# Where the keys, values and their halves of every second segment are made, and where the output transposes stand, in a sparse-attention kernel on eight Trainium2 cores

## The chip, the cores and the metric

The kernel runs on all 8 NeuronCores of one Trainium2 chip. The cores share nothing: each computes 2 of the 16 images. The time is the device time of the slowest core in microseconds, and lower is better. The engines are called as in the profile: PE (TensorE matmuls), PEld (its weight loads), DVE (VectorE), ACT (ScalarE), POOL (GpSimd), SP (SyncE, which only starts DMAs here).

## The reference

Input is x, 16 images of 128 channels x 32 x 32, float32, so 1024 tokens of 128 channels per image. Three blocks follow each other, each with a residual:

1. A convolutional attention of 1x1 convolutions with batch norm (group norm ahead of it). It is done before the part that is changed.
2. Four layers of sparse attention with 8 heads of 32 channels, on layer-normed tokens; behind the second and the fourth layer there is a feed-forward block (FFN: 128 to 256, leaky ReLU, back to 128).
3. A mixture of 8 experts, of which each token takes its best 2.

One attention layer, cut to what is computed:

```python
kc, vc = kb.mean(3), vb.mean(3)            # blocks of 4 tokens: 256 per image
pc = msoftmax(q @ kc * scale, cmask)       # token by block, causal
oc = pc @ vc
top = top_k(where(not_own, pc, -1), 1)     # the best block that is not the token's own
sf = q @ keys(own block, top block) * scale
of = msoftmax(sf, pos <= t) @ values(own block, top block)
ow = softmax over the token itself and the one before it
o  = g[0] * oc + g[1] * of + g[2] * ow
x  = x + o @ Wo
```

For each token and head the kernel thus has to find one block and fetch that block's 4 keys and 4 values.

## The kernel before

**Segments, steps, units.** The attention part is a row of 16 segments: 4 layers x 2 images x 2 halves (G = 2). A segment is 512 tokens, held as 4 tiles (R = 4) of 128 tokens, token 4n + r in tile r. Segment k has g = k % 2: a *first segment* (g = 0) sees the 128 blocks of its own half, a *second segment* (g = 1) those of both halves, in two chunks. A unit is one tile and 4 of the 8 heads (CH = 2), so a segment has PER = 8 units, and there are 128. Every engine walks over the same steps s, with q = s % 8 the step within the segment. "Step -2 of segment k" is step 6 of segment k-1.

**One step.** PE transposes the exponentials of unit s (L1397) per chunk and in between computes the scores of unit s+1 (L1326, mask L1333); multiplies the block probabilities with the block values (`pv`, L1412); fetches the chosen keys and values of unit s-1 with a product of a one-hot matrix and all keys and values (`gather`, L1341); and forms the one-hot matrix of unit s (`hot`, L1420). ACT, in its order, copies `e_blk` out of PSUM (L1168), takes the exponentials of unit s+1 (L1136, two entries for each of 4 heads, after DVE's `neg_max`, L1777), copies `pv_t`, `v_sel` (L1197) and `hot` (L1203). DVE marks the candidates (`hot0`, L1786), takes the maxima of the next scores, sums the output terms of a tile (L1849) on odd steps, multiplies queries with chosen keys (`prod`, L1794) and sums them (L1800). POOL multiplies values with weights (L999, L1562) and makes the small products of weights, and gates the sums (L1625); DVE's reciprocals (L1836) wait for these.

**Projections between the steps.** All that is done once per segment is cut into jobs and hung into the steps at four places: before the step's work (0), after the transposes and scores (1), after `pv` (2), at the end (3). `HEAD` (L799) lists the jobs that prepare segment k, as (step relative to the segment's start, place): `ht` (transposed norm), `qt` (queries), `kc` and `vc` (block means of keys and values), `qk r` (queries and keys of tile r by token), `vg r` (values and gates of tile r). `TAIL` (L798) lists those that finish the segment before: `ot` (transposes of the output, L1281), `wo` (product with Wo, L1286) and, with an FFN, `fht`, `ff1` twice, `ff2`. PE makes the product, ACT evacuates it at the same place of its own order (`wo` and `ff2` are added by DVE). All these products, and `pvt`, `e`, `pv` and `hot`, share four PSUM banks in turn: PE waits until the bank's product of four places earlier has been evacuated (L1234).

**Exact fetching, whole or in halves.** The gather must return float32 keys and values unchanged. The kernel has two ways. *Whole*: one float32 product per head and chunk with `kv` itself (L1360). *Halves*: ACT writes the high half of `kv` in a shorter format (`high`, L1122, operation L1129, 128 x 1024), DVE subtracts it to get the low half (`low_part`, L1023, operation L1026), and PE makes one product with each (L1365). High and low are each made for heads 0 to 3 and 4 to 7, one after the other. `WHOLE_UNITS` (L1011) says how many units of a segment gather their own chunk whole: 4 in a first and 2 in a second segment. The chunk of the half before is always gathered by halves. High halves are made in steps 1 and 2 of every segment (L1169), low halves in steps 4 and 5 of a first and 2 and 3 of a second segment (L2001).

**Products that nobody reads.** Ahead of `ot`, PE waits for the sum of the last output terms of the segment (`o_tok`, DVE L1849, which in turn needs POOL's terms). Before this wait it issues 6 or 10 bf16 products of 512 columns into the bank that `ot` overwrites (`keep_warm`, L1306; `WARM`, L1009): 6 when a first, 10 when a second segment is being finished.

After step 127 a list, `FINISH`, orders the last tail and the experts.

## Time and profile before

| what | us |
|---|---|
| median of 3 runs | 1137.21 |
| lowest and highest | 1135.55, 1144.97 |
| the profiled execution: span of its slowest core (core 5), first to last instruction | 1134.2 |
| spans of the eight cores | 1125.8 to 1134.2 |

The profile is of one execution. Its span leaves out what lies before the first and after the last instruction. The slowest core's trace is the one read here. The attention steps take about 920 us of it: the first unit's transposes start at 103.6 us and the last unit's end near 1035 us. Granted clock 1.00 is 2.4 GHz and 0.50 is 1.2 GHz.

### The profile page before, as it was taken

To read this page: it belongs to the slowest core of one execution; us is meant where nothing else is said; L and a number is where in the kernel's file an instruction comes from. 1 tells how busy PE (TensorE), PEld (TensorE's weight loads), DVE (VectorE), ACT (ScalarE), POOL (GpSimd) and SP (SyncE) were. 2 spreads that over 40 slices of the span, in tenths; PEclk is the share of its full clock that TensorE was granted. 3 is DMA by queue.
4 is the path that set the end of the run, shared out by engine and by line. 5 is a ranking of instruction groups with operands and counts; after the bars stand their busy time and mean duration, and the time that the engine had idled before them with its cause. 6 is when DMAs were issued, how large, how long until landed. Compare 5 with 4: busy or idle time off the path is not lost.

```text
span 1134.2 us, 22780 instructions; the slowest of 8 cores (1125.8 to 1134.2 us)
## 1 busy us (share of the span) xinstructions
PE 1052.4 (93%) x7524; PEld 729.8 (64%) x7524; DVE 872.6 (77%) x1801; ACT 756.6 (67%) x2365; POOL 681.0 (60%) x1072
## 2 busy tenths in 40 slices
PE   4988999999999999889998999999999998998898
PEld 2755566766676677567766676667666765665676
DVE  4363778797878887878877887888788876788786
ACT  2345687868786868667776777787768775864343
POOL 2112557586758684958676767685768677576310
PEclk9989999999999999999998999999999998998999
DMA  4000000000000000000000000000000000001000
GB/s 128 1 19 28 1 10 2 11 1 11 1 10 1 30 1 11 1 11 1 7 5 6 25 2 11 5 7 2 10 6 6 2 10 1 30 1 56 1 19 20
DMA packets 8034, 14.53 MB, mean 13 GB/s; under 512 B 1208, under 2 KB 3968, under 8 KB 7792
## 3 DMA queue, kind: packets, MB, share of 16 engines
q1 hardware_dynamic: 7920, 13.08, 3.6%
q8 instruction: 63, 1.03, 0.4%
q14 instruction: 51, 0.42, 0.1%
HBM read 6.80 MB, written 2.10 MB: 8 GB/s over the span
## 4 chain that ended last, share of the span: by engine, by line
PE 39%; DVE 30%; ACT 15%; POOL 9%; issue 7%; DMA 1%; SPq 0%; DVEq 0%; POOLq 0%; ACTq 0%
ACT e_tok L1136 7%; PE ps L1365 6%; DVE neg_max L1777 5%; PE ps L1326 4%; PE ps L1397 4%; DVE hot L1786 3%; DVE prod L1794 3%; DVE lg L1800 3%; DVE o_tok L1849 2%; POOL own_prod L1517 2%; DVE kv_part L1026 2%; ACT v_sel L1197 2%; PE ps L1412 2%; PE ps L1490 2%; DVE lg L1856 2%
## 5 line engine op out<-in xcount | busy, mean ns | idle before, releaser
L1136 ACT ACTIVATE e_tok<-ps,neg_max 128x128 f32<-128x128 f32 (+1 forms) x384 | 156.5, 423 | 102.8 <-DVE neg_max L1777 102.8
L1365 PE MATMUL ps<-kv_part,hot 128*128 128x256 f32 x1152 | 188.4, 306 | 0.0
L1365 PEld LDWEIGHTS ps<-kv_part,hot 128*128 128x128 f32 x1152 | 155.2, 190 | 18.2 <-issue 10.4
L1326 PE MATMUL ps<-k_mean,big_a 32*128 32x256 f32 (+1 forms) x1024 | 153.8, 376 | 4.0 <-ACT e_tok L1136 3.4
L1794 DVE TENSOR_TENSOR prod<-ps,qs 128x512 f32<-128x512 f32 x128 | 87.7, 685 | 81.9 <-ACT v_sel L1197 81.4
L999 POOL TENSOR_TENSOR terms<-v_sel,pt 128x512 f32<-128x512 f32 x126 | 146.9, 1226 | 4.9
L1849 DVE TENSOR_REDUCE o_tok<-terms 128x256 f32<-128x1792 f32 (+1 forms) x64 | 141.2, 2207 | 1.1 <-POOL terms L1553 1.1
L1786 DVE TENSOR_SCALAR hot<-e_blk,e_top 128x512 bf16<-128x512 f32 x192 | 100.9, 534 | 36.9 <-ACT e_blk L1073 34.4
L1073 ACT ACTIVATE e_blk<-ps 128x512 f32<-128x512 f32 x192 | 116.5, 633 | 18.2 <-PE ps L1397 17.1
L1397 PE MATMUL ps<-const,e_tok 128*128 128x128 f32 x768 | 123.9, 284 | 0.9 <-ACT hot L1073 0.3
L1326 PEld LDWEIGHTS ps<-k_mean,big_a 32*128 32x128 f32 x1024 | 77.2, 184 | 53.4 <-issue 41.0
L1073 ACT ACTIVATE hot<-ps 128x512 fp32r<-128x512 f32 x192 | 111.2, 626 | 0.0
L1517 POOL TENSOR_TENSOR own_prod<-qs,kv 128x256 f32<-128x256 f32 (+1 forms) x64 | 105.7, 1662 | 5.8 <-ACT kv L1073 5.8
L1397 PEld LDWEIGHTS ps<-const,e_tok 128*128 128x128 f32 x768 | 84.1, 141 | 37.3 <-ACT hot L1073 13.9
L1360 PE MATMUL ps<-kv,hot 128*128 128x256 f32 x384 | 102.9, 391 | 0.0
L1197 ACT ACTIVATE v_sel<-ps 128x512 f32<-128x512 f32 x128 | 79.3, 620 | 21.5 <-PE ps L1365 13.2
L1777 DVE TENSOR_REDUCE neg_max<-ps 128x4 f32<-128x512 f32 (+1 forms) x96 | 90.9, 947 | 0.8 <-PE ps L1333 0.7
L1800 DVE TENSOR_REDUCE lg<-prod 128x16 f32<-128x512 f32 x128 | 87.8, 686 | 4.4
L1562 POOL TENSOR_TENSOR terms<-kv,pt 128x256 f32<-128x256 f32 (+1 forms) x64 | 89.6, 1401 | 0.1
L1625 POOL TENSOR_TENSOR sums<-sums,gates 128x24 f32<-128x24 f32 x64 | 15.0, 235 | 112.7 <-DVE sums L1826 111.7
L1136 ACT ACTIVATE e_tok<-ps,neg_last 128x256 f32<-128x256 f32 (+1 forms) x128 | 52.1, 421 | 41.8 <-DVE neg_last L1777 41.8
L1136 ACT ACTIVATION_READ_ACCUMULATOR e_tok<-ps,neg_max 128x1 f32 x384 | 79.6, 207 | 0.0
(241 smaller groups left out, 2306.2 us busy)
## 6 DMA issues: line engine op xcount, KB each, us to landing
kv_prev<-kv SPq DMA_DIRECT2D x16, 254.0 KB
w<-nsa_w SPq DMA_DIRECT2D x1, 1050.0 KB
w<-nsa_w SPq DMA_DIRECT2D x2, 525.0 KB, 3.7
kv<-x SPq DMA_DIRECT2D x2, 512.0 KB, 7.0
x_store<-v_sel SPq DMA_DIRECT2D x2, 512.0 KB, 2.6
qs<-x_store SPq DMA_DIRECT2D x2, 512.0 KB, 3.2
own_prod<-moe_w SPq DMA_DIRECT2D x2, 512.0 KB, 4.8
out<-kv SPq DMA_DIRECT2D x4, 256.0 KB, 2.0
```

The source lines that it names most:

```text
L999: return engine.tensor_tensor(terms[:, u // CH % 2, a * P:(a + 1) * P, 0:R].rearrange("p (h d) j -> p h j d", h=HC), v_sel[:, u % VSLOTS, ...
L1073: ins = nc.scalar.activation(dst, src, func, **kw)
L1136: nc.scalar.activation(e_tok[:, s % 2, h, 0:n], score(s, h), ACT.Exp, bias=max_of(s)[:, h:h + 1], accum_out=sums[:, t, 0, a * HC + h:a * H ...
L1326: last = nc.tensor.matmul(score(u, h), qT[rows, a, t * P:(t + 1) * P], k_mean[rows, seg // G % 2, a, 0:n], start=pair == 0, stop=False)
L1365: last = nc.tensor.matmul(dst, one, kv_part[:, c, part, a * HC + h, :], start=(c == 0 and part == 0), stop=(c == g and part == PARTS - 1))
L1397: last = nc.tensor.transpose(dst[:, h * P:(h + 1) * P], e_tok[:, s % 2, h, c * P:(c + 1) * P], ident)
L1517: nc.gpsimd.tensor_tensor(own_prod[:, slot:slot + n].rearrange("p j (h d) -> p j h d", h=H), q, keys, ALU.mult).then_inc(own_mul, 1)
L1777: nc.vector.tensor_reduce(max_of(u).rearrange("p (k b) -> p k b", k=PAIRS), scores(u), AX.X, ALU.max, negate=True).then_inc(negmax_ready, 1)
L1786: nc.vector.tensor_scalar(hot0[:, c, :], chunks(e_blk, u)[:, c, :], e_top[:, 0:1], None, ALU.is_ge).then_inc(hot0_ready, 1)
L1794: nc.vector.tensor_tensor(prod[:, u % 2], gathers[:, :, :, 0, :], q.unsqueeze(2).broadcast_to([P, HC, R, DH]), ALU.mult).then_inc(kdot_rea ...
L1800: nc.vector.tensor_reduce(lg[:, t, a * HC:(a + 1) * HC, R:2 * R], prod[:, u % 2], AX.X, ALU.add).then_inc(sel_ready, 1)
L1849: nc.vector.tensor_reduce(o_tok[:, r, :], terms[:, tile % 2, :, 0:terms_count(tile)], AX.X, ALU.add).then_inc(o_ready, 1)
```

## The change

1. The second segments get a list of their own (`SECOND_HEAD`). The first segments keep the old one. In the new one qk 0, qk 3 and qk 1 are made in step -2, and vg 3, vg 0, qk 2, vg 1 and vg 2 in step -1; nothing is left in step 0, where qk 2, vg 1 and vg 2 stood.
2. `WHOLE_UNITS` of a second segment becomes 0: all its gathers go by halves, 16 products per unit instead of 8 + 4.
3. High halves of a second segment are made at the very end of steps -1 and 0 on ACT, behind place 3, instead of in steps 1 and 2 ahead of place 1. Low halves are made in steps 0 and 1 on DVE instead of 2 and 3. First segments keep theirs (`LOW_STEP` takes over what `WHOLE_UNITS` said of them).
4. `ot` moves in all segments from place 0 to place 1 of step 4, behind the transposes of the exponentials and the next scores, and ACT's copies of it from ahead of `pvt` and `e_blk` to behind them.
5. `keep_warm` is no longer called: 8 x 6 + 8 x 10 = 128 products fewer.

```diff
-        TAIL = ((4, 0), (4, 2), (6, 1), (6, 3), (7, 1), (7, 3))
-        HEAD = (((-4, 3), "ht"), ((-3, 1), "qt 0"), ((-3, 2), "qt 1"), ((-2, 2), "kc"), ((-2, 2), "qk 0"),
-                ((-2, 3), "qk 3"), ((-1, 1), "vg 3"), ((-1, 2), "vc"), ((-1, 2), "qk 1"), ((-1, 3), "vg 0"), ((0, 1), "qk 2"),
-                ((0, 2), "vg 1"), ((0, 3), "vg 2"))
+        TAIL = ((4, 1), (4, 2), (6, 1), (6, 3), (7, 1), (7, 3))
+        FIRST_HEAD = ...
+        SECOND_HEAD = (((-4, 3), "ht"), ((-3, 1), "qt 0"), ((-3, 2), "qt 1"), ((-2, 1), "qk 0"), ((-2, 2), "kc"), ((-2, 2), "qk 3"),
+                        ((-2, 3), "qk 1"), ((-1, 1), "vg 3"), ((-1, 1), "vg 0"), ((-1, 2), "vc"), ((-1, 2), "qk 2"), ((-1, 3), "vg 1"),
+                        ((-1, 3), "vg 2"))
+        HEADS = (FIRST_HEAD, SECOND_HEAD)
...
-            for (n, place), job in HEAD:
+            for (n, place), job in HEADS[k % G]:
...
-        WARM = (6, 10)
-        WHOLE_UNITS = (2 * CH, CH)
+        WHOLE_UNITS = (2 * CH, 0)
+        LOW_STEP = (2 * CH, 0)
...
-                        if now and q in (1, 2):
+                        if now and g == 0 and q in (1, 2):
                             high(seg, q - 1)
...
                         evacuate_all(s, 3)
+                        if now and q in (0, PER - 1) and (s + 1) // PER % G == 1:
+                            high((s + 1) // PER, (q + 1) % PER)
...
-                            if n == 0:
-                                keep_warm(bank, WARM[g])
...
-                            if WHOLE_UNITS[seg % G] <= q < WHOLE_UNITS[seg % G] + CH:
-                                low_part(dve, nc.vector, seg, q - WHOLE_UNITS[seg % G], low_ready)
+                            if LOW_STEP[seg % G] <= q < LOW_STEP[seg % G] + CH:
+                                low_part(dve, nc.vector, seg, q - LOW_STEP[seg % G], low_ready)
```

## Rows read from the trace of the kernel before

**Rows 1.** The page: busy time (share of the span) xinstructions, and the chain's shares by engine.

```profile
...
PE 1052.4 (93%) x7524; PEld 729.8 (64%) x7524; DVE 872.6 (77%) x1801; ACT 756.6 (67%) x2365; POOL 681.0 (60%) x1072
...
PE 39%; DVE 30%; ACT 15%; POOL 9%; issue 7%; DMA 1%; SPq 0%; DVEq 0%; POOLq 0%; ACTq 0%
...
```

**Rows 2.** Stretches, steps of segment 3: us, busy (x) of each engine, PEclk.

```profile
...
263.17:270.46 7.29, 6.92 (x55) 4.49 (x54) 4.03 (x8) 6.17 (x24) 4.94 (x8) 1.00 0.07 26
270.46:277.39 6.93, 6.93 (x57) 4.87 (x56) 6.30 (x9) 6.12 (x19) 4.54 (x8) 1.00 0.03 9
...
284.10:292.75 8.65, 8.60 (x70) 5.68 (x68) 8.54 (x13) 6.09 (x20) 8.57 (x12) 1.00 0.01 2
292.75:300.98 8.23, 8.23 (x74) 6.46 (x75) 6.58 (x18) 5.29 (x16) 6.55 (x10) 1.00 0.00 1
...
```

**Rows 3.** Chain of waits, steps 2 to 4 of segment 3: start us, us, what.

```profile
...
281.56 1.13 DVE kv_part L1026
...
289.25 1.56 ACT e_tok L1136 x7
...
291.73 0.98 ACT hot L1073 x2
...
292.75 0.66 PE ps L1397 x4
...
```

**Rows 4.** Timeline of ACT, segment 3: start us, us, what, xcount [idle before].

```profile
...
271.57 0.46 ACT L1073 ACTIVATE kv<-ps 128x256 f32<-128x256 f32 x1
...
271.90 1.18 ACT L1073 ACTIVATE e_blk<-ps 128x512 f32<-128x512 f32 x2
272.86 1.17 ACT L1129 ACTIVATE kv_part<-kv 128x1024 fp32r<-128x1024 f32 x1
274.84 0.47 ACT L1136 ACTIVATE e_tok<-ps,neg_max 128x256 f32<-128x256 f32 x1 [0.81 <-DVE neg_max L1777]
...
```

**Rows 5.** Timeline of DVE, segment 3.

```profile
...
270.81 0.69 DVE L1794 TENSOR_TENSOR prod<-ps,qs 128x512 f32<-128x512 f32 x1 [3.11 <-ACT v_sel L1197]
...
277.61 0.69 DVE L1794 TENSOR_TENSOR prod<-ps,qs 128x512 f32<-128x512 f32 x1 [0.27 <-ACT v_sel L1197]
...
291.22 1.39 DVE L1026 TENSOR_TENSOR kv_part<-kv,kv_part 128x1024 fp32r<-128x1024 f32 x1
...
294.52 0.30 DVE L1836 RECIPROCAL inverse<-sums 128x24 f32<-128x24 f32 x1 [0.37 <-POOL sums L1625]
...
```

**Rows 6.** Timeline of POOL, segment 3: beside the low half.

```profile
...
281.51 3.17 POOL L999 TENSOR_TENSOR terms<-v_sel,pt 128x512 f32<-128x512 f32 x2
...
```

**Rows 7.** Timeline of POOL, segment 8: the same products alone.

```profile
...
579.16 2.15 POOL L999 TENSOR_TENSOR terms<-v_sel,pt 128x512 f32<-128x512 f32 x2
...
```

**Rows 8.** Timeline of PE, steps 1 to 3 of segment 3.

```profile
...
273.74 0.51 PE L1365 MATMUL ps<-kv_part,hot 128*128 128x256 f32 x2
...
276.52 0.38 PE L1424 MATMUL ps<-hot,trib 128*128 128x512 bf16 x1
...
287.37 2.17 PE L1365 MATMUL ps<-kv_part,hot 128*128 128x256 f32 x16
...
290.05 1.46 PE L1309 MATMUL ps<-maskb,identb 128*128 128x512 bf16 x6
291.36 1.09 PE L1281 MATMUL ps<-const,o_tok 128*128 128x128 f32 x8
...
```

**Rows 9.** Timeline of ACT, segment 7, step 0.

```profile
...
500.25 0.60 ACT L1073 ACTIVATE e_blk<-ps 128x512 f32<-128x512 f32 x1 [0.62 <-PE ps L1397]
...
```

**Rows 10.** Timeline of PE, segment 8, step 3.

```profile
...
584.39 2.32 PE L1309 MATMUL ps<-maskb,identb 128*128 128x512 bf16 x10
...
```

**Rows 11.** Timeline of DVE, segment 8, the end of step 3.

```profile
...
591.64 0.30 DVE L1836 RECIPROCAL inverse<-sums 128x24 f32<-128x24 f32 x1 [3.02 <-POOL sums L1625]
...
```

**Rows 12.** Stretches, segment 8, steps 5 and 6.

```profile
...
599.80:603.20 3.40, 2.24 (x18) 1.38 (x17) 3.40 (x3) 3.40 (x15) 3.30 (x5) 1.00 0.00 0
603.20:610.00 6.80, 6.05 (x31) 4.73 (x29) 3.66 (x8) 1.80 (x7) 6.14 (x9) 0.50 0.01 2
...
```

More of the change, by code:

```diff
@@ L794, in at @@
             JOBS.setdefault(place, []).extend(jobs)
-        TAIL = ((4, 0), (4, 2), (6, 1), (6, 3), (7, 1), (7, 3))
-        HEAD = (((-4, 3), "ht"), ((-3, 1), "qt 0"), ((-3, 2), "qt 1"), ((-2, 2), "kc"), ((-2, 2), "qk 0"),
-                ((-2, 3), "qk 3"), ((-1, 1), "vg 3"), ((-1, 2), "vc"), ((-1, 2), "qk 1"), ((-1, 3), "vg 0"), ((0, 1), "qk 2"),
-                ((0, 2), "vg 1"), ((0, 3), "vg 2"))
+        TAIL = ((4, 1), (4, 2), (6, 1), (6, 3), (7, 1), (7, 3))
+        FIRST_HEAD = (((-4, 3), "ht"), ((-3, 1), "qt 0"), ((-3, 2), "qt 1"), ((-2, 2), "kc"), ((-2, 2), "qk 0"),
+                      ((-2, 3), "qk 3"), ((-1, 1), "vg 3"), ((-1, 2), "vc"), ((-1, 2), "qk 1"), ((-1, 3), "vg 0"), ((0, 1), "qk 2"),
+                      ((0, 2), "vg 1"), ((0, 3), "vg 2"))
+        SECOND_HEAD = (((-4, 3), "ht"), ((-3, 1), "qt 0"), ((-3, 2), "qt 1"), ((-2, 1), "qk 0"), ((-2, 2), "kc"), ((-2, 2), "qk 3"),
+                        ((-2, 3), "qk 1"), ((-1, 1), "vg 3"), ((-1, 1), "vg 0"), ((-1, 2), "vc"), ((-1, 2), "qk 2"), ((-1, 3), "vg 1"),
+                        ((-1, 3), "vg 2"))
+        HEADS = (FIRST_HEAD, SECOND_HEAD)
         def jobs_at(u, place):
```

## The prediction

> **What bounds the kernel now.** I read the page first. TensorE (PE) is busy 93% of the span, but the chain that ended last is on PE for only 39% of it; VectorE (DVE) has 30% and ScalarE (ACT) 15% [rows 1]. A PE that looks full is thus often not what the next step waits for. The reader is to see that split, and then ask at which steps each engine holds the chain.
>
> The change mostly touches steps 0 to 3 of the eight second segments, so I cut segment 3 into steps at the first transpose of the exponentials (L1397). Steps 0, 1, 3 and 4 take 7.29, 6.93, 8.65 and 8.23 us; PE is busy for all of it but 0.37 us of step 0 and 0.05 us of step 3 [rows 2]. By this view alone each PE instruction removed is time gained. The chain of waits says otherwise: it runs over DVE and ACT (`kv_part`, exponentials, `hot`) until the transposes at 292.75, and from there over PE alone [rows 3]. So steps 0 to 3 are a loop of dependences on ACT and DVE that PE only just keeps up with; step 4 and those behind it are PE's own. In a first segment (segment 8) step 3 ends otherwise: DVE sits idle for 3.02 us, until GpSimd (POOL) delivers the gated sums [rows 11].
>
> The loop, in ACT's order: four exponentials, `pv_t`, `v_sel`, two `hot` copies, [key/value copies], two `e_blk` copies, then DVE's `candidates` and `largest`, then the next four exponentials. Whatever is put between `hot` and `e_blk` lengthens the step; what stands behind `e_blk` is free as long as ACT waits there. Today both high halves stand behind it: after the one at 272.86 ACT still waits 0.81 us for `neg_max` [rows 4].
>
> **The change, part by part, on segment 3.**
>
> *Copies and high halves.* At the end of step -1 ACT now evacuates vg 1 and vg 2 where it had vg 0 (one such pair takes 0.33: 271.57 to 271.90), then runs the first high half, then `e_blk`. The half lasts 1.17 in the row and overlaps its neighbours by some 0.1, so I take 1.0 [rows 4]. That is +1.3 on the exponentials of step 1. Bounds: 0, if ACT would have waited anyway, and 0.33 + 1.17 + 0.2 for a wait on its own last copy = 1.7. I take 1.3, since ACT comes to `e_blk` without an idle gap in these rows: 271.57, 271.90. At step 0, vg 1 and vg 2 are gone (-0.66), but the second high half stands ahead of `e_blk` (+1.0): +0.35, in all +1.65 when the exponentials of step 2 begin. qk 2 moves from step 0 to -1 and qk 0 and 1 one place earlier, into places ahead of exponentials for which ACT waits: 0 on ACT; PE has +0.65 and +0.94 us in steps -2 and -1, and each has more idle than that except behind an FFN tail.
>
> *Low halves.* DVE's two subtractions move from steps 2 and 3 to steps 0 and 1. In step 0 one fits in DVE's 3.11 us of idle: 0 (up to 0.3). In step 1 it stands ahead of `prod`, where only 0.27 plus 0.12 us is free [rows 5]: 1.13 [rows 3] less 0.39 is +0.75, and the reciprocals behind it are at +2.4. The candidates of step 2 stand behind them; they had some 0.3 us to spare, so the exponentials of step 3 are at +2.1. In step 2 DVE then lacks its 1.13, but `prod` meets a `v_sel` that is now late (0.5): -0.65, so the exponentials of step 4 are at +1.4. In step 3 the 1.39 us half [rows 5] is gone, ahead of work that PE does not wait for.
>
> *Whole gathers.* A gather with the whole product takes PE 2.78 us (273.74 to 276.52), one of 16 halves 2.0 (the row's 2.17 less the overlap) [rows 8]: -0.77 in each of steps 1 and 2, and 1.6 us of qk 2, vg 1 and vg 2 leave step 0. But PE does not end those steps' waits, so I count it at nothing. What covers it is the loop above; without that cover it would be worth 3.1 us.
>
> *Output transposes and unread products.* Six products (290.05 to 291.36, 1.31 us) go, and the eight transposes (0.93 apart from the next work) move behind the first transposes and scores of step 4 [rows 8]. The exponentials of step 4 end at 290.81 [rows 3], yet PE starts step 4 at 292.75: 1.9 us late. At +1.4 it would start at 292.3, so 0.45 earlier. Step 4 is PE's own, and now holds 8.23 + 0.93 us; `wo` also waits for two ACT copies that begin only after `e_blk` (0.2). So 9.35 us, and step 5 begins at 301.65 where it was 300.98: +0.65. From there PE does what it did, up to the gather of step 0 of the next segment.
>
> POOL decides the candidates of step 4: DVE waited 0.37 us for it at 294.52 [rows 5]. Its work follows the reciprocals (+2.4), but its two products took 3.17 us beside the low half [rows 6] and 2.15 alone [rows 7]: -1.0, and a little from the second half; it delivers at +0.8, some 4 us before PE's step 4 needs `hot`. It is next in line, not the bound. The Trainium skill (SBUF — State Buffer, section SBUF: two separate sides) says that whichever of a VectorE operation with two SBUF inputs and a GpSimd operation starts first holds the pair, and the other is fully blocked. The trace agrees nearly: 1.02 us lost to a half of 1.13. By that rule the half moved into step 0 can itself be held there by POOL's products, for up to 1 us, and 0.2 of it would show behind `v_sel`: 8 x 0.2 = 1.6 us more than my sum.
>
> *First segments.* Their ten products (2.3 us [rows 10]) and the later transposes let PE reach step 5 some 0.4 us earlier. Nothing comes of it: DVE is held by POOL until 591.64 [rows 11] and then works without a gap through step 5. 0 (bounds -0.4 and +2.7, see the clock). In the last tail the products fill a wait for `o_tok`: 0.
>
> *Behind an FFN tail* (second segments 7, 9 and 15) step 0 waits for PE, not ACT: before the second `e_blk` ACT idles 0.62 us [rows 9], and more before the first. The 1.3 of the first part shrinks to 0.1; everything behind is 1.2 earlier: +0.65 - 1.2 = -0.55.
>
> **Sum.** Five second segments at +0.65 = +3.3 (1, 3, 5, 11, 13), three at -0.55 = -1.7, eight first segments at 0: +1.6. The profiled span is 1134.2 us, 3.0 below the median of the runs (1137.2), which holds the launch and the spread of executions; the sum is within one segment's working and so carries over: 1137.2 + 1.6 = 1138.8, say 1139 us. Each second segment's number can be off by 1.2 either way (five terms, each with a bound of some 0.5): 10 us in all, so 1129 to 1149 for this case.
>
> **Rivals.**
> 1. *PE was the bound after all* in steps 0 to 3. For it: the 93%, and steps with no idle PE. Against: the chain. Then steps 0 to 3 fall to the loop without extras, about 6.6 us each (step 1's 6.93 less the 0.33 of vg 2): 26.4 against 29.6 (263.17 to 292.75 [rows 2]), and step 4 takes 0.93 more. That is -2.3 per second segment, -18 in all: 1137 - 18 = 1119 us. If even the loop gives way, PE's own sum holds, 0.37 + 1.6 + 0.77 + 0.77 + 1.31 = 4.8 per second segment, -38: 1099 us. I take 1116 for it, near the first. It needs the high halves to cost nothing.
> 2. *The clock.* The products kept PE at work while it waited for `o_tok`. In segment 8, PE waited 1.16 and 0.75 us in the stretch from 599.8; then the granted clock fell from 1.00 to 0.50, from 2.4 to 1.2 GHz, for 6.8 us [rows 12]. Without its ten products PE waits about 1.8 us at the end of step 3 of a first segment, with light work before and behind. If the clock falls there, `wo` and the gather, 3.7 us at 2.4 GHz, take up to 3.5 more; 0.4 plus 0.4 of slack come off, so up to 2.7, and 2 on average over seven first segments: +14, 1139 + 14 = 1153 us. It decides from the point where `prod` of step 3 waits for the gather. Against: waits of 1.7 us elsewhere in first segments had no fall.
> 3. *ACT's order costs more*: the first high half also waits for the copy just before it, and the halves collide with POOL's products in all segments; +2.3 per second segment, +18, 1155 us.
> 4. *It does not do what it says*: the wait for `o_tok` stays on PE, one place later. Then step 4 does not start 0.45 us earlier: 8 x 0.45 = 3.6 on top of the sum, 1142 us, inside the forecast's own range.
>
> **How the numbers follow.** Forecast with rival 4: 0.52; rival 1: 0.18; rival 2: 0.18; rival 3: 0.12. About 1% is what a measurement of this kernel tells from no change. Of the forecast 0.44 is within 1%, 0.04 on each side; of rival 1 0.16 is faster; of rival 2 and rival 3 together 0.22 is slower and 0.08 within; the rest is within. So faster 0.20, same 0.54, slower 0.26. The range reaches from 1116 (the half of rival 1 below it left out, 0.09) to 1156 (the upper part of rivals 2 and 3 left out, 0.1).
>
> **What would show it.** Right: step 0 and step 1 of a second segment lengthen (to about 7.5 and 7.4), ACT's `kv_part` stands directly ahead of `e_blk`, PE shows idle of about 1 us in steps 0 and 1, step 3 shortens by a microsecond or more and step 4 grows to 9.3; POOL's products take 2.1. The clock stays at 1.00 in step 4 of first segments. Wrong: if steps 0 to 3 of a second segment sum to 27 us or less, rival 1; if PEclk shows 0.5 in steps 3 and 4 of first segments and these lengthen, rival 2; if the steps sum to over 31, rival 3.

## The result, and the profile after

The changed kernel takes 1172.3 us against 1136.4 us for the one before, a ratio of 1.031 with a 95% interval of 1.024 to 1.038: slower, and above the forecast range. Times below are given by such ratios, times 1136.4. The ratios leave out executions in which one die (four cores) ran longer at a lower granted clock; the profiled one of e9_pool_waits is of this kind, so it is read on core 0, of the other die.

The profiled execution has a span of 1170.4 us on its slowest core, again core 5. The page, with the group of VectorE's candidate marks, first after the change, then that group before it:

```profile
...
PE 1047.5 (90%) x7396; PEld 732.1 (63%) x7396; DVE 889.9 (76%) x1801; ACT 758.4 (65%) x2365; POOL 672.3 (57%) x1072
...
PE 44%; DVE 25%; ACT 15%; issue 7%; POOL 7%; DMA 1%; SPq 0%; DVEq 0%; ACTq 0%; POOLq 0%
...
L1790 DVE TENSOR_SCALAR hot<-e_blk,e_top 128x512 bf16<-128x512 f32 x192 | 116.6, 623 | 50.3 <-ACT e_blk L1077 48.1
...
```

```profile
...
L1786 DVE TENSOR_SCALAR hot<-e_blk,e_top 128x512 bf16<-128x512 f32 x192 | 100.9, 534 | 36.9 <-ACT e_blk L1073 34.4
...
```

Against [rows 1] TensorE has 128 products fewer and is busy 5 us less, while the span is 36 us longer. The group to stop at is the candidate marks (`hot0`, below just marks): the same 192 instructions take 16 us more. No part of the change touches them.

The steps of segment 3, the same places as in [rows 2], now steps 0, 1, 2, 3 and 4 (us, busy (x) of PE, PEld, DVE, ACT, POOL, then PEclk):

```profile
...
267.21:275.49 8.28, 5.43 (x45) 3.20 (x46) 5.91 (x7) 5.03 (x18) 6.66 (x8) 1.00 0.07 25
275.49:284.50 9.01, 6.46 (x56) 4.35 (x56) 7.72 (x9) 5.99 (x19) 3.64 (x6) 1.00 0.00 0
284.50:290.94 6.44, 6.11 (x56) 4.07 (x54) 6.21 (x14) 4.54 (x16) 3.80 (x10) 1.00 0.01 3
290.94:298.07 7.13, 6.38 (x56) 4.34 (x56) 6.52 (x8) 4.97 (x18) 7.05 (x11) 1.00 0.00 0
298.07:307.41 9.34, 9.08 (x84) 7.30 (x83) 6.75 (x19) 6.67 (x19) 7.13 (x11) 1.00 0.01 3
...
```

Steps 0 and 1 grew from 7.29 and 6.93 to 8.28 and 9.01 us, with TensorE idle for 2.9 and 2.6 us of them. Step 3 fell from 8.65 to 7.13, and step 4 grew from 8.23 to 9.34. The clock is 1.00 in all of them, so this segment shows the dependences alone. Step -1, which [rows 2] doesn't have, grew by 1.23 too.

Added up on core 5 by the same cuts, after less before: step -1 of the second segments +9.4 us; their steps 0 to 4 +6.4, +19.2, -3.2, -12.8 and +8.9 us; steps 3 to 6 of the first segments +6.7. That is +34.6. The attention part starts 0.85 earlier, and from the start of its last step to the end the span takes 2.45 longer, which gives the 36.2 between the spans.

ScalarE in segment 3, beside [rows 4]:

```profile
...
267.58 0.29 ACT L1077 ACTIVATE gates<-ps 128x24 f32<-128x24 f32 x1
267.95 1.06 ACT L1133 ACTIVATE kv_part<-kv 128x1024 fp32r<-128x1024 f32 x1
...
269.18 1.08 ACT L1077 ACTIVATE e_blk<-ps 128x512 f32<-128x512 f32 x2
273.42 0.47 ACT L1140 ACTIVATE e_tok<-ps,neg_max 128x256 f32<-128x256 f32 x1 [3.16 <-DVE neg_max L1781]
...
276.92 1.10 ACT L1133 ACTIVATE kv_part<-kv 128x1024 fp32r<-128x1024 f32 x1
277.87 1.13 ACT L1077 ACTIVATE e_blk<-ps 128x512 f32<-128x512 f32 x2
...
```

The half stands directly ahead of `e_blk`, and it begins only when the last copy ahead of it has ended (267.87). Behind `e_blk` ScalarE now waits 3.16 us for `neg_max`, where [rows 4] had 0.81. ScalarE isn't late: it waits for VectorE. VectorE before the change, in steps 0 and 1:

```profile
...
265.57 1.00 DVE L1786 TENSOR_SCALAR hot<-e_blk,e_top 128x512 bf16<-128x512 f32 x2
...
272.70 0.97 DVE L1786 TENSOR_SCALAR hot<-e_blk,e_top 128x512 bf16<-128x512 f32 x2
...
```

and after it:

```profile
...
269.88 1.07 DVE L1790 TENSOR_SCALAR hot<-e_blk,e_top 128x512 bf16<-128x512 f32 x1 [1.55 <-ACT e_blk L1077]
...
270.86 1.40 DVE L1790 TENSOR_SCALAR hot<-e_blk,e_top 128x512 bf16<-128x512 f32 x1
...
278.62 0.80 DVE L1790 TENSOR_SCALAR hot<-e_blk,e_top 128x512 bf16<-128x512 f32 x1 [0.53 <-ACT e_blk L1077]
...
279.34 1.50 DVE L1790 TENSOR_SCALAR hot<-e_blk,e_top 128x512 bf16<-128x512 f32 x1
...
```

The pairs took 1.00 and 0.97 us. After, each of the four marks has a row, and they sum to 2.38 and 2.23 us with their overlap taken off. GpSimd before:

```profile
...
267.12 2.14 POOL L999 TENSOR_TENSOR terms<-v_sel,pt 128x512 f32<-128x512 f32 x2
...
273.30 2.20 POOL L1517 TENSOR_TENSOR own_prod<-qs,kv 128x256 f32<-128x256 f32 x2
...
```

and after, beside those four marks, the last row answering to [rows 6]:

```profile
...
269.54 1.12 POOL L1003 TENSOR_TENSOR terms<-v_sel,pt 128x512 f32<-128x512 f32 x1
...
270.54 1.44 POOL L1003 TENSOR_TENSOR terms<-v_sel,pt 128x512 f32<-128x512 f32 x1
...
271.83 1.85 POOL L1566 TENSOR_TENSOR terms<-kv,pt 128x768 f32<-128x768 f32 x1
...
278.41 0.72 POOL L1521 TENSOR_TENSOR own_prod<-qs,kv 128x256 f32<-128x256 f32 x1
...
279.10 1.47 POOL L1521 TENSOR_TENSOR own_prod<-qs,kv 128x512 f32<-128x512 f32 x1
...
280.52 0.92 POOL L1521 TENSOR_TENSOR own_prod<-qs,kv_prev 128x256 f32<-128x256 f32 x1
...
289.12 1.16 POOL L1003 TENSOR_TENSOR terms<-v_sel,pt 128x512 f32<-128x512 f32 x1
...
```

Before, both pairs of marks (265.57 and 272.70) begin ahead of GpSimd's long products (267.12 and 273.30). After, the first mark is at 269.88, behind a product that began at 269.54, and in step 1 at 278.62, behind one from 278.41. Add start and duration row by row: the products end at 270.66, 271.98, 279.13 and 280.57, the marks at 270.95, 272.26, 279.42 and 280.84, each 0.27 to 0.29 us behind the product it met. And each next product, which starts beside a mark, is longer for it. Read so, the two engines take turns. The chain of waits runs over such a mark:

```profile
...
270.86 1.40 DVE hot L1790
...
```

TensorE, beside [rows 3] and [rows 8]:

```profile
...
267.21 0.66 PE L1401 MATMUL ps<-const,e_tok 128*128 128x128 f32 x4 [0.63 <-ACT hot L1077]
...
275.49 0.63 PE L1401 MATMUL ps<-const,e_tok 128*128 128x128 f32 x4 [2.50 <-ACT e_tok L1140]
...
290.94 0.63 PE L1401 MATMUL ps<-const,e_tok 128*128 128x128 f32 x4 [0.33 <-ACT e_tok L1140]
...
300.68 1.04 PE L1285 MATMUL ps<-const,o_tok 128*128 128x128 f32 x8
...
```

It waits 0.63 us at the first transposes (for a bank that holds `hot`), 2.50 at those of step 1, and 0.33 at those of step 3, while `ot` stands at 300.68 behind `score`, as the change says.

In first segments the outcome depends on the clock. Segment 10, steps 3 and 4, before:

```profile
...
699.98:708.72 8.74, 7.89 (x53) 4.80 (x52) 8.39 (x14) 5.14 (x18) 8.66 (x13) 1.00 0.01 3
708.72:715.20 6.48, 6.48 (x53) 5.11 (x51) 5.05 (x15) 3.63 (x14) 5.90 (x9) 1.00 0.00 0
...
```

and segments 2 and 10 after:

```profile
...
231.52:238.70 7.18, 4.83 (x36) 3.02 (x34) 7.04 (x13) 3.85 (x16) 7.10 (x11) 1.00 0.00 0
238.70:246.56 7.86, 7.39 (x62) 6.01 (x60) 6.21 (x17) 4.93 (x16) 7.28 (x11) 1.00 0.01 2
...
```

```profile
...
719.89:727.06 7.17, 4.82 (x35) 3.01 (x33) 7.03 (x13) 3.83 (x16) 7.09 (x11) 1.00 0.00 1
727.06:736.08 9.02, 8.83 (x61) 7.11 (x59) 6.73 (x18) 5.04 (x16) 8.44 (x13) 0.81 0.01 2
...
```

15.22 us became 15.04 in segment 2, where the clock held. In segment 10 they are 16.19: step 4 has a mean granted clock of 0.81, 3.4 us of it at 1.2 GHz. Ahead of it TensorE waits 1.9 us for `pv_t` in step 3.

### The profile page after: what moved, and what is told of

The parts are those of the page before. It is cut to its first block, busy times and chain, and to the rows that moved or that the text cites. A ratio compares the mean times of both kernels' runs of the same rounds, so it can differ in the third digit from the quotient of the medians.

```text
span 1170.4 us, 22540 instructions; the slowest of 8 cores (1159.4 to 1170.4 us)
## 1 busy us (share of the span) xinstructions
PE 1047.5 (90%) x7396; PEld 732.1 (63%) x7396; DVE 889.9 (76%) x1801; ACT 758.4 (65%) x2365; POOL 672.3 (57%) x1072
## 4 chain that ended last, share of the span: by engine, by line
PE 44%; DVE 25%; ACT 15%; issue 7%; POOL 7%; DMA 1%; SPq 0%; DVEq 0%; ACTq 0%; POOLq 0%
PE ps L1369 7%; ACT e_tok L1140 6%; PE ps L1330 5%; DVE neg_max L1781 5%; PE ps L1401 4%; DVE hot L1790 4%; DVE prod L1798 3%; DVE o_tok L1853 3%; PE ps L1290 2%; DVE lg L1804 2%; PE ps L1494 2%; ACT v_sel L1201 2%; PE ps L1280 2%; PE ps L1416 2%; PE ps L1481 1%
## 5 line engine op out<-in xcount | busy, mean ns | idle before, releaser
L1369 PE MATMUL ps<-kv_part,hot 128*128 128x256 f32 x1280 | 195.2, 306 | 0.0
L1369 PEld LDWEIGHTS ps<-kv_part,hot 128*128 128x128 f32 x1280 | 172.1, 200 | 17.6 <-issue 13.3
L1330 PE MATMUL ps<-k_mean,big_a 32*128 32x256 f32 (+1 forms) x1024 | 159.6, 389 | 4.0 <-ACT e_tok L1140 3.4
L1790 DVE TENSOR_SCALAR hot<-e_blk,e_top 128x512 bf16<-128x512 f32 x192 | 116.6, 623 | 50.3 <-ACT e_blk L1077 48.1
L1401 PE MATMUL ps<-const,e_tok 128*128 128x128 f32 x768 | 127.2, 290 | 26.3 <-ACT e_tok L1140 21.6
L1003 POOL TENSOR_TENSOR terms<-v_sel,pt 128x512 f32<-128x512 f32 x126 | 138.9, 1163 | 4.9
L1330 PEld LDWEIGHTS ps<-k_mean,big_a 32*128 32x128 f32 x1024 | 79.8, 190 | 55.1 <-issue 42.6
L1521 POOL TENSOR_TENSOR own_prod<-qs,kv 128x256 f32<-128x256 f32 (+1 forms) x64 | 102.3, 1608 | 5.8 <-ACT kv L1077 5.8
L1428 PE MATMUL ps<-hot,trib 128*128 128x512 bf16 x192 | 74.5, 388 | 5.0 <-DVE hot L1790 4.9
L1591 POOL TENSOR_TENSOR ls<-lg,smax 128x64 f32<-128x64 f32 x64 | 21.3, 332 | 96.3 <-DVE smax L1826 80.8
```

What stands on the lines that cost most here:

```text
L1003: return engine.tensor_tensor(terms[:, u // CH % 2, a * P:(a + 1) * P, 0:R].rearrange("p (h d) j -> p h j d", h=HC), v_sel[:, u % VSLOTS, ...
L1330: last = nc.tensor.matmul(score(u, h), qT[rows, a, t * P:(t + 1) * P], k_mean[rows, seg // G % 2, a, 0:n], start=pair == 0, stop=False)
L1369: last = nc.tensor.matmul(dst, one, kv_part[:, c, part, a * HC + h, :], start=(c == 0 and part == 0), stop=(c == g and part == PARTS - 1))
L1401: last = nc.tensor.transpose(dst[:, h * P:(h + 1) * P], e_tok[:, s % 2, h, c * P:(c + 1) * P], ident)
L1790: nc.vector.tensor_scalar(hot0[:, c, :], chunks(e_blk, u)[:, c, :], e_top[:, 0:1], None, ALU.is_ge).then_inc(hot0_ready, 1)
```

## The experiments

Each ratio is to runs of the kernel before on the same chip.

| kernel | ratio, 95% interval | us above before |
|---|---|---|
| after | 1.0310 [1.0244, 1.0377] | 35.2 |
| e1_high_behind | 1.0137 [1.0095, 1.0179] | 15.6 |
| e2_warm_back | 1.0262 [1.0221, 1.0303] | 29.8 |
| e3_both | 1.0084 [1.0055, 1.0113] | 9.5 |
| e4_only_unwarm | 1.0223 [1.0182, 1.0263] | 25.3 |
| e5_only_list | 1.0185 [1.0162, 1.0209] | 21.0 |
| e6_pad_long | 1.0220 [1.0192, 1.0248] | 25.0 |
| e7_pad_short | 1.0060 [1.0039, 1.0081] | 6.8 |
| e8_late_ot | 1.0048 [1.0032, 1.0063] | 5.5 |
| e9_pool_waits | 1.0126 [1.0058, 1.0194] | 14.3 |
| e10_keep_step1 | 1.0060 [1.0031, 1.0089] | 6.8 |
| e11_keep_waits | 0.9986 [0.9961, 1.0010] | -1.6 |
| e12_before_waits | 0.9996 [0.9976, 1.0016] | -0.5 |

**e1_high_behind, e2_warm_back, e3_both.** From the changed kernel: the high halves of second segments behind `e_blk` again, in steps 0 and 1; the unread products and the early `ot` back; and both.

```diff
+                        if now and g == 1 and q in (0, 1):
+                            high(seg, q)
...
-                        if now and q in (0, PER - 1) and (s + 1) // PER % G == 1:
-                            high((s + 1) // PER, (q + 1) % PER)
```

```diff
-        TAIL = ((4, 1), (4, 2), (6, 1), (6, 3), (7, 1), (7, 3))
+        TAIL = ((4, 0), (4, 2), (6, 1), (6, 3), (7, 1), (7, 3))
+        WARM = (6, 10)
...
+                            if n == 0:
+                                keep_warm(bank, WARM[g])
```

> The changed kernel with the high halves of second segments made in steps 0 and 1, behind the e_blk copies, instead of at the ends of steps -1 and 0. Theory A (the halves stand ahead of e_blk, so DVE's marks of the candidates come later and fall into POOL's products, which hold them up): most of the 3.6 us per second segment come back, 8 x 2.5 to 3 = 20 to 26 us, so 1146 to 1152 us, and the two marks of step 0 take about 1 us together again instead of 2.4. Theory B (the clock, since the unread products are gone): no more than 5 us come back, 1167 us or more. Theory C (the low half ahead of prod in step 1 is the cost): at most 10 us come back, 1162 us.

> The changed kernel with the unread products and the output transposes back at place 0 of step 4; all else as changed. Theory A: only the first segments' loss comes back (about 1 us in six of them) and second segments lose the 0.9 us that the earlier start of step 4 gave them: 1163 to 1172 us, with the granted clock still falling in step 1 of second segments. Theory B: the clock stays up in all attention steps and 20 us or more come back, 1150 us or less.

> Both edits together: what stays of the change is the new list of jobs, low halves in steps 0 and 1, and no whole gathers. Theory A: 1136 to 1146 us, near the kernel before. Theory C: 1155 us or more, since the low half still stands ahead of prod in step 1.

The first edit gives back 19.6 us of 35.2, the second 5.4 (less than the two intervals can tell from nothing), both 25.7. All three came out inside the range of their theory A. In e1_high_behind step 0 is at -0.05 and step 1 at +0.16 where the clock holds, where the changed kernel had +0.98 and +2.1. The two marks of these steps there take 1.67 and 1.09 us in the mean of the eight second segments (their durations added), against 2.65 and 2.27 in the changed kernel (before: 1.39 and 0.97). So the place of the halves matters, yet 1.5 us of copies ahead of `e_blk` don't explain 3.1 us per segment. Step 0's marks did not come back to the 1 us that was expected; e5_only_list shows why. What is left of e3_both is step -1 (+1.24), and step 1 of three segments of core 5, where the clock is low for 10.2 us: TensorE idles 2.0 us in step 0 of segment 3, the first row, and step 1, the second, takes 10.74 us where it was 6.93:

```profile
...
262.99:270.22 7.23, 5.21 (x46) 3.18 (x46) 6.18 (x7) 5.04 (x19) 5.88 (x8) 1.00 0.07 27
270.22:280.96 10.74, 10.74 (x56) 7.31 (x57) 8.72 (x12) 6.87 (x21) 4.58 (x8) 0.52 0.01 3
...
```

**e4_only_unwarm.** From the kernel before: only the unread products go, `ot` stays at place 0.

```diff
-                            if n == 0:
-                                keep_warm(bank, WARM[g])
```

> The kernel before without its unread products, nothing else changed (the output transposes stay at place 0). Theory A: first segments lose about 1 us each where the clock falls, second ones gain up to 1 us in step 3, since PE then starts step 4 earlier: 1132 to 1145 us. Theory B: 1160 us or more, with the clock falling in most segments.

This edit alone costs 25 us, far above theory A. Steps 1 to 6 of second segments don't change on any core (within 0.04 us); theory B, with falls of the clock in most segments, holds for the first ones only. There steps 3 and 4 together lose 1.6 us where the clock is low in them for 3.4 us, 3.1 for 6.8 and 4.1 to 4.7 for 10.2, shown here for segment 2 on core 3:

```profile
...
223.46:233.65 10.19, 7.09 (x44) 5.02 (x42) 8.44 (x15) 5.65 (x19) 10.02 (x14) 0.80 0.00 0
233.65:242.89 9.24, 9.24 (x54) 7.23 (x52) 6.29 (x15) 3.24 (x12) 6.03 (x9) 0.66 0.01 2
...
```

10.2 us of these 19.4 are at 1.2 GHz. The products are worth some 25 us with `ot` at place 0. In the changed kernel, with `ot` behind the next scores, losing them costs far less: e1_high_behind (no products, late `ot`) less e3_both (products, early `ot`) is 6 us.

**e5_only_list.** From the kernel before: only the second segments' list.

```diff
-            for (n, place), job in HEAD:
+            for (n, place), job in HEADS[k % G]:
```

> The kernel before with only the second segments' list of jobs changed; halves and whole gathers stay in their old steps, the products stay. Theory A (the list alone delays the first transposes of a second segment, since their PSUM bank now waits for ACT's copy of hot: 1.2 us behind segments without an FFN tail, and gives 0.3 us back behind those with one): 5 x 1.2 - 3 x 0.3 = +5 us, 1140 to 1143 us, and step 1 of second segments unchanged. Theory D (the list is free, all of the loss is in the halves and the clock): 1137 us, within 2 us. Theory E (the list lets the clock fall in step 1): 1150 us or more.

It takes 21 us more, far above what the list's own waits cost: +1.2 in step -1, -0.1 in step 0, +0.2 in step 1. The rest is step 1 where the clock falls in it: +3.1 for 6.8 us at 1.2 GHz and +4.7 for 10.2. This is theory E. Which segments these are differs by core: 1, 3 and 5 on cores 0, 5 and 7; 5, 11 and 13 on cores 1, 3 and 6; all five on cores 2 and 4.

The list also delays a mark by itself. The first transposes of step 0 wait for a bank that holds `hot` (0.63 us in segment 3) and come 1.2 us later; the second `e_blk` copy waits for the transposes, and the second mark starts beside GpSimd's products. Segment 3 on core 3, where a mark alone takes 0.49:

```profile
...
267.86 1.39 DVE L1790 TENSOR_SCALAR hot<-e_blk,e_top 128x512 bf16<-128x512 f32 x1 [0.60 <-ACT e_blk L1077]
...
```

So some 0.9 of the 1.4 us that the marks of step 0 gained comes with the list alone, and e1_high_behind and e3_both, which keep the list, keep it.

**e6_pad_long, e7_pad_short.** From the kernel before: one ScalarE copy that nobody reads, at the end of step -1 of each second segment, of 1024 columns (1.05 us) and of 512 (0.5 us).

```diff
                         evacuate_all(s, 3)
+                        if now and q == PER - 1 and g == 0:
+                            nc.scalar.activation(spare[:, 0:1024], kv_flat[:, 0:1024], ACT.Copy)
```

> The kernel before with one more ACT copy of 128 x 1024 (the size of a high half, about 1.05 us) at the end of step -1 of each second segment, read by nobody. It delays e_blk as the changed kernel's first high half does, and changes nothing else. Theory A (delayed marks of the candidates fall into POOL's products and are held up): behind segments without an FFN tail step 0 grows by 1.5 to 2.5 us, more than the copy, and the two marks of step 0 take over 1.6 us together: 1143 to 1152 us. Theory F (only a chain on ACT): step 0 grows by at most 1.0 us, the marks stay at 1.0 us, 1141 to 1145 us.

> As e6_pad_long with half the copy (128 x 512, about 0.5 us). Theory A: the second mark ends just before POOL's products begin (267.1 in the profile before, where the marks ended at 266.5), so step 0 grows by 0.5 us only and the marks stay at 1.0 us: 1139 to 1142 us, and the step from 0.5 to 1.0 us of copy costs more than twice as much. Theory F: half of what e6_pad_long costs.

A delay of 1.05 us lengthens step 0 by 1.7 us in most second segments; one of 0.5 lengthens it by 0.5. The added 0.65 of the long one is the marks. In segment 3 of e6_pad_long they begin 0.2 us ahead of GpSimd's products and the pair takes 1.76 us: the first mark, ahead of the products, 0.49, and the second, behind the start of one, 1.27.

```profile
...
262.13 1.76 DVE L1789 TENSOR_SCALAR hot<-e_blk,e_top 128x512 bf16<-128x512 f32 x2 [1.00 <-ACT e_blk L1074]
...
```

```profile
...
262.35 2.57 POOL L1000 TENSOR_TENSOR terms<-v_sel,pt 128x512 f32<-128x512 f32 x2
...
```

The short one leaves them at 0.97 in this segment, as in 1, 5, 11 and 13. Theory A holds in the steps; both totals came out above its range (1161.4 and 1143.2 us), since both also move the falls of the clock: into step 1 of some second segments (+3.1 and more) in the long one, into the last steps of some first segments (+2.2) in the short one. With step 0 at some 8 x 1.7 = 14 us the long one is 25 in all.

**e8_late_ot.** From the kernel before: `ot` at place 1, no unread products when a first segment is finished, and the ten of a second one ahead of `pvt` in its bank.

```diff
-        TAIL = ((4, 0), (4, 2), (6, 1), (6, 3), (7, 1), (7, 3))
+        TAIL = ((4, 1), (4, 2), (6, 1), (6, 3), (7, 1), (7, 3))
...
                             dst = free(("pvt", s // CH - 1, 0))
+                            if s % PER == 4 and s > PER and g == 0:
+                                keep_warm(dst, WARM[1])
```

> The kernel before with the output transposes at place 1 of step 4; no unread products while a first segment is being finished, and while a second one is, its ten stay at place 0 (ahead of pvt, in its bank, waiting for nothing). In the runs so far, steps 3 and 4 of second segments gave 1.55 and cost 1.1 us with the late transposes and no products: -0.45 us x 8 = -3.6 us; first segments keep their clock: 0. So 1133 us, ratio 0.997. If the clock falls in first or second segments all the same, 1137 us or more.

It is 5.5 us slower, where 3 us faster was expected. Steps 3 and 4 of second segments come to -0.3 (-1.4 and +1.1), first segments to 0.0 by the end of step 6 where the clock holds, but on core 0 it now falls at the end of segments 4, 10 and 12, nearly all in step 7: some +2.2 each for 6.8 us.

**e9_pool_waits, the test of the marks.** From the changed kernel: GpSimd waits for the marks of the step, in step 0 ahead of its products of values and weights and in step 1 ahead of its own-block products. The work is the same.

```diff
                         if by_gpsimd(CH * tile):
+                            if r == 2 and g == 0:
+                                pool.wait_ge(hot0_ready, CHUNKS_BEFORE[PER * (seg + 1) + 1])
...
                             if ahead:
+                                if seg % G == 0:
+                                    pool.wait_ge(hot0_ready, CHUNKS_BEFORE[PER * (seg + 1) + 2])
                                 own_products(seg + 1, range(3))
```

> The kernel after, with two waits on GpSimd and nothing else: ahead of its products of the second segment's step 0 (269.54 in the trace of after) it waits for that step's two candidate marks, and ahead of its own-block products of step 1 (278.41) for that step's. The work is the same. Theory A (the marks are slow because they run beside GpSimd's products, 2.38 and 2.23 us against 1.00 and 0.97 before, and they carry the exponentials of steps 1 and 2): marks back at 1.0 us in both steps, step 1 of a second segment falls from +2.1 to between +0.2 and +1.0 against before where the clock holds, 1154 to 1162 us. Theory B (the marks are slow for another reason, or GpSimd's products, now 1 us later, become the end that is waited for): the step stays at +2 or more, 1168 to 1176 us.

35.2 us became 14.3: two waits, with nothing removed, took off 21 us (each of the two ratios is uncertain by some 7.6 us, so this difference by some 11; the steps below are not). VectorE and GpSimd in segment 3 (core 0), then the stretches of steps 0 and 1:

```profile
...
262.15 0.97 DVE L1794 TENSOR_SCALAR hot<-e_blk,e_top 128x512 bf16<-128x512 f32 x2 [1.56 <-ACT e_blk L1077]
...
269.50 0.97 DVE L1794 TENSOR_SCALAR hot<-e_blk,e_top 128x512 bf16<-128x512 f32 x2 [0.54 <-ACT e_blk L1077]
...
```

```profile
...
263.36 3.10 POOL L1003 TENSOR_TENSOR terms<-v_sel,pt 128x512 f32<-128x512 f32 x2 [1.62 <-DVE hot L1794]
...
270.55 1.99 POOL L1521 TENSOR_TENSOR own_prod<-qs,kv 128x256 f32<-128x256 f32 x2 [1.22 <-DVE hot L1794]
...
```

```profile
...
259.48:266.38 6.90, 5.21 (x45) 3.21 (x46) 4.42 (x7) 5.05 (x19) 4.00 (x7) 1.00 0.07 27
266.38:274.14 7.76, 6.37 (x55) 4.34 (x57) 6.47 (x9) 6.00 (x19) 5.45 (x9) 1.00 0.01 3
...
```

The marks take 0.97 us in both steps and in every second segment. GpSimd stands idle 1.62 and 1.22 us for them, and neither ScalarE nor VectorE waits for it in these steps. Steps 0 and 1 fall from 8.28 and 9.01 to 6.90 and 7.76 us. Theory A stands, theory B falls. Step 1 came to +0.8 in most second segments, as expected; the time came out 3 us below A's range, as step 0 gained too (-0.4 against before, where the changed kernel had +0.98). That a wait on the less loaded engine makes the kernel faster is the reader's sign that the two engines held each other, and that the loss wasn't in the work.

**e10_keep_step1, e11_keep_waits.** From e3_both: eight unread products ahead of the transposes of step 1 of second segments; then the two waits of e9_pool_waits with them.

```diff
                                 dst = free(("e", s, c))
+                                if g == 1 and s % PER == 1 and c == 0:
+                                    keep_warm(dst, 8)
                                 pe.wait_ge(exp_ready, HC * (s + 1))
```

> The kernel of e3_both (high halves behind e_blk in steps 0 and 1, unread products and the output transposes' place as before) with eight more unread products in step 1 of each second segment, ahead of the transposes of its exponentials, where TensorE waits 2.0 us for them (268.2 to 270.2 in e3_both's trace). Theory C (what is left of e3_both's +10 us is the granted clock that falls in that step, +3.65 to +4 us for 10.2 us at 1.2 GHz): no fall in step 1 of a second segment, 1136 to 1141 us. Theory D (the new list itself holds step 1, or the falls go to other steps whatever one covers): 1145 to 1150 us.

> e10_keep_step1 and the two waits of e9_pool_waits together. In e3_both the second mark of step 0 still took 0.9 us more beside GpSimd (1.38 against 0.49) and in step 1 0.8 more. Theory A: the marks at 0.5 each, step 1 up to 1 us shorter than in e10_keep_step1 where ScalarE and VectorE carry it, 1131 to 1139 us. Rival: TensorE carries those steps once the clock holds, so the marks don't matter, and GpSimd's later start adds up to 1 us per segment: 1138 to 1146 us.

In e10_keep_step1 the products fill the wait, and step 1 of segment 3 takes 7.17 us with the clock at 1.00, where e3_both had 10.74 at 0.52:

```profile
...
270.27 1.89 PE L1316 MATMUL ps<-maskb,identb 128*128 128x512 bf16 x8
272.37 0.66 PE L1406 MATMUL ps<-const,e_tok 128*128 128x128 f32 x4 [0.21 <-ACT e_tok L1141]
...
```

```profile
...
265.23:272.37 7.14, 6.93 (x54) 3.92 (x54) 6.09 (x7) 4.94 (x18) 5.79 (x8) 1.00 0.07 27
272.37:279.54 7.17, 6.40 (x56) 4.37 (x57) 6.65 (x10) 6.09 (x19) 4.47 (x7) 1.00 0.02 5
...
```

No second segment of core 5 has a fall left, which is theory C's mechanism. Its number was missed by 2 us (expected 1136 to 1141, by the ratio 1143.2): in segments 6 and 8 of core 5 the clock falls in steps 6 and 7, at a cost of 3.2 and 1.6 us beyond the list's own 0.9. The overlap of the intervals with e3_both's leaves the total of the gain unproved; the steps show it. With the waits added the time is that of the kernel before (0.9986). Theory A holds for both: steps 0 to 3 of segment 1 gain 0.53, 0.23, 0.26 and 0.16 us, 1.2 in all, and step -1 costs 1.23.

**e12_before_waits.** From the kernel before: the two waits alone, as a control.

> The kernel before with the two waits of e9_pool_waits and nothing else, to see what they do where the marks are not late. Theory A (the waits matter only where a mark meets GpSimd's products): the marks of steps 0 and 1 stay at 1.0 us in six second segments, and in segments 7 and 9, where the first two took 0.98 and 1.25, they come to 0.5 each and step 1 begins up to 1.2 us earlier; 1133.5 to 1137 us. Rival (the waits help by themselves, by what they do to GpSimd's order or to where the clock falls, and so did in e9 and e11): 1115 to 1130 us. Other rival (GpSimd starts later and is waited for): 1138 to 1145 us.

No change in the time (0.9996). The waits do nothing where no mark is late: in six second segments steps 0 to 6 stay within 0.4 us; in segments 7 and 9 the marks of step 0 go from 2.2 to 0.9 us (overlap taken off) and the step loses 0.8. So what the waits gave in e9 was not a gain of their own.

## Why the prediction was wrong, by its own steps

**The step that failed is the silent one: that VectorE's marks take what they took.** The part on copies and high halves counted what ScalarE's order adds, and passed it on unchanged through `candidates` to the exponentials. In segment 3, counted from the exponentials of step -1, the marks of step 0 begin 1.49 us later (forecast 1.3) and end 2.87 later, since they last 1.38 longer. In step 1 they begin 3.10 later, so step 1's own part is +0.23 (forecast 0.35), and then last 1.26 longer: the exponentials of step 2 are at +4.36, against a forecast of 1.65. Forecast plus 1.38 and 1.26 is 4.29. From there on each following term was about right again: the exponentials of steps 3 and 4 are at +4.45 and +3.89, so those two steps add 0.09 and -0.56 (forecast 0.45 and -0.7). Step 5 begins at +3.63 and the forecast was +0.65; the missing 2.98 is again these 2.64 and small change. Eight times 2.64 is 21 us, and e9_pool_waits took off 21, give or take 11. (The whole group of marks grew by 16 only, since others got shorter: those of step 3 from 1.55 to 1.28 us in the mean.)

**A smaller step missed with it.** The forecast put the moved products at nothing, as TensorE had idle time in steps -2 and -1. Yet step -1 grew by 1.23: TensorE waits at its end for a bank with `hot`. For the copies the forecast had +0.33 and then -0.66; with the list alone, e5_only_list is at +1.2 in step -1 and gets back 0.1 in step 0.

**Its check.** With the marks held apart, a second segment where the clock holds costs +1.23 - 0.4 + 0.8 - 0.3 - 1.5 + 1.1 = +0.9 us on core 0, behind an FFN +0.9 - 1.4 + 0.8 - 0.3 - 1.5 + 1.1 = -0.4. The forecast had +0.65 and -0.55. The sum was near for a kernel in which a late mark meets nobody; not each of its terms was, as step -1 shows.

**The rule I looked at in the wrong place.** The forecast weighed a VectorE instruction held by GpSimd, but for the low half only, at 0.2 us. The rows that it needed were in the trace of before: GpSimd's products start 0.55 us behind the end of the marks in step 0, and ahead of their end in step 1 already, at 273.30. A delay of 1.3 us had to bring them together. In the changed kernel each mark ends 0.27 to 0.29 us behind the product that it met, and none gets ahead of it. The Trainium skill says that whichever starts first has the shared pair of ports for the whole instruction and the other is fully blocked, and it names VectorE operations in a 2-port mode beside those with two SBUF inputs (SBUF — State Buffer, section SBUF: two separate sides). The traces agree, with those ends. I had taken from it the low half, which has two inputs, and passed over the mark, which has one; in which mode the mark runs no run shows. So that late marks and GpSimd's products hold each other is shown by the runs; that it is this pair of ports which they share is the reading of it. The low half that I did price was held too, in step 0, at no cost: it took 1.40 us where the chain of before has 1.13 [rows 3], and VectorE then waits 1.43 us for `v_sel`:

```profile
...
273.31 1.40 DVE L1030 TENSOR_TENSOR kv_part<-kv,kv_part 128x1024 fp32r<-128x1024 f32 x1
...
```

**Right: steps 3 and 4.** -1.5 and +1.1, together the -0.45 that was forecast, in every second segment whatever the delay ahead of it. GpSimd's products take 2.13 us (forecast 2.1). e8_late_ot has nearly the same with the rest left as it was.

**Whole gathers at nothing.** No run undoes this part alone, so it stays argued, and only for one of the two steps at stake, 1 and 2. In step 1 TensorE is idle for 2.6 us, more than the 0.77. In step 2 it is idle for 0.33 us only, so there a whole gather could have lengthened the step. Step 2 took 6.71 us and takes 6.44, and this -0.27 is in every run with half gathers where the clock holds, and not in e5_only_list, which keeps the whole ones. These runs also have the low half out of step 2, so which of the two gives it is open.

**First segments.** Where the clock holds they are at -0.2 in steps 3 and 4 and even again after steps 5 and 6 (forecast 0). Where it falls, step 4 costs +2.5 to +3.3, and the two steps together +1.0 to +2.3. That is rival 2, in its place and at the lower part of its price: +6.7 us on core 5, half of what it gave. It came on top of the forecast and not in its place. Of the two waits that rival 2 names ahead of the fall in segment 8 only that of 1.16 us is ahead of it: the 0.75 us are in the stretch in which the clock is low already [rows 12].

**The rivals.** Rival 3 named both ingredients, the half that waits for its copy and halves that collide with GpSimd, but priced them at +2.3 and thought of the halves; the marks were the ones to be held. Rival 1 is out: TensorE was not the bound, its idle time grew. Rival 4 didn't happen, as steps 3 show. By the prediction's own signs, steps 0 and 1 were to be 7.5 and 7.4 us and are 8.28 and 9.01, and steps 0 to 3 sum to 30.9, where over 31 was to mean rival 3: the sign was near, the cause another.

**The clock in step 1.** In the changed kernel it falls there too, for 6.8 us in six second segments of core 5, at a cost of some 0.2 us, since TensorE has 2.6 us of idle time there (in segment 7 it is low for 9.3 us, and the cost is 1.3). e1_high_behind took away the idle time and paid +2.25 for such a fall. So the parts don't add: what an edit gives back in waiting, the clock can take, and only with both covered (e11_keep_waits) is the time of before reached again.

Open stays what decides in which segment the clock falls: it differs by core in one and the same execution. The 2.45 us at the end go with the clock as well: from the start of the last step on it is low for 15.2 us, and was for 8.8 before. All eight cores of before, low for 3.4 to 9.4 us there, need 110.5 to 110.8 us for this stretch; those of the changed kernel, low for 12.1 us or more, 112.9 to 114.5.

## What to carry to other kernels

Before an instruction on the path is delayed, look at what runs on GpSimd in the next 2 us: an old gap of 0.5 us between a VectorE instruction with SBUF operands and GpSimd's products is part of the schedule, and a wait that keeps GpSimd behind cost nothing here, where it had slack. A new wait of TensorE can cost twice, once by itself and once by the work behind it at 1.2 GHz, so both are priced, and covering a long one with unread products or with the next work in its order is worth a trial. And an edit is read step by step: sums over a kernel hide that one step pays for the others.

## What the runs showed of the hardware

- A mark (128 x 512, float32 in SBUF to bf16) takes 0.49 us alone, and 0.80 to 1.50 us in segment 3 where it starts behind a product of GpSimd. GpSimd pays as well: the product that started beside the end of the first mark took 1.44 us, the one before it 1.12.
- The order of the start decides, and 0.5 us is enough: the same two marks took 0.97 us behind a copy of 0.5 us and 1.76 behind one of 1.05 us.
- 6.8 us at the granted clock of 1.2 GHz cost 3.1 us in a step that TensorE fills, 0.2 us in the same step where it waits.
- The clock falls at different segments on the cores of one execution, with the same program: in e5_only_list in step 1 of three second segments on six cores and of five on two.
